# Carry rows of an adjacency made for four chunks at a time

## What was changed

The carry rows of four chunks (16 sub-chunks) are written by one pair of VectorE operations, ahead of the one-hots of the first of the four. They lie behind the one-hots in the unused end of `rings`, in two places used in turn, and the two `carry` buffers are gone. So that the place in `carry` is known when the program is written, VectorE and TensorE go through this stage in a loop of eight chunks a turn, with four chunks ahead of it and eight behind it written out; ScalarE and the DMA queue keep the loop of two. `hot_ready` is now signalled by the last one-hot operation.

```diff
--- before.py
+++ after.py
@@ -14,6 +14,7 @@
 SUB = 3
 SUBS = ALL // SUB
 PER = ECH // SUB
+CARRY = 4
 TILES = 812
 CH = 14
 CHUNKS = TILES // CH
@@ -107,6 +108,10 @@
         hot_h = [rings[:, s * HOT_H:(s + 1) * HOT_H].bitcast(bf16).rearrange("p (j h e) -> p j h e", h=P, e=2) for s in range(2)]
         hot_l = [rings[:, 2 * HOT_H + s * HOT_L:2 * HOT_H + (s + 1) * HOT_L].bitcast(bf16)
                  .rearrange("p (j m e) -> p j m e", m=LS * WIN, e=2) for s in range(2)]
+        at = 2 * (HOT_H + HOT_L)
+        CW_ALL = CARRY * PER * LS // 2
+        carry = [rings[:, at + s * CW_ALL:at + (s + 1) * CW_ALL].bitcast(bf16).rearrange("p (u l) -> p u l", l=LS) for s in range(2)]
+        assert at + 2 * CW_ALL <= rings.shape[1]
         dst_f, src_f, l_f, rel_f, base_f = (rings[:, k * ALL:(k + 1) * ALL] for k in range(5))
         gw1_blocks = rings[:, 5 * ALL:5 * ALL + GROUP * FEAT]
         slot_matrix = rings[0:CH + 1, 5 * ALL + GROUP * FEAT:5 * ALL + GROUP * FEAT + SLOTS]
@@ -125,7 +130,6 @@
         parts = parts_all.rearrange("p (k t f) -> p k t f", k=3, f=FEAT)
         gcn_parts = parts_all.rearrange("p (t k f) -> p t k f", k=3, f=FEAT)
 
-        carry = [sb(f"carry{s}", [P, PER, LS], bf16) for s in range(2)]
         gidx = sb("gidx", [P, ALL], i32)
         src_h = sb("src_h", [P, ALL], bf16)
         key_ln = sb("key_ln", [P, ALL], bf16)
@@ -296,6 +300,15 @@
             for c in range(ECHUNKS - 2, ECHUNKS):
                 step(c, c % 2, c // 2 + 1)
 
+        def steps_of_eight(eng, step):
+            for c in range(4):
+                step(c, c % 2, c // 2 + 1, c % 4, 0)
+            with nc.Fori(0, (ECHUNKS - 4) // 8 - 1, engines=[eng.engine], hint_back_edge=True) as i:
+                for k in range(4, 12):
+                    step(i * 8 + k, k % 2, i * 4 + (k // 2 + 1), k % 4, k // 4 % 2)
+            for c in range(ECHUNKS - 8, ECHUNKS):
+                step(c, c % 2, c // 2 + 1, c % 4, c // 4 % 2)
+
         def pairs_until(g, c):
             return c * PAIRS + g * (CHUNKS * PAIRS)
 
@@ -660,20 +673,25 @@
             def of_two(row, c):
                 return row[:, ds(c * ECH, ECH)].rearrange("p (j o e) -> p j o e", o=1, e=2)
 
-            def make_hot(c, s, m):
+            def make_carry(c, p):
+                subs = CARRY * PER
+                mine = carry_key[:, ds(c * PER, subs)].rearrange("p (k o) -> p k o", o=1)
+                nc.vector.tensor_tensor(carry[p][:, :, 0:NT], mine.to_broadcast([P, subs, NT]),
+                                        iota[:, 0:NT].rearrange("p (o l) -> p o l", o=1).to_broadcast([P, subs, NT]), ALU.is_equal)
+                nc.vector.tensor_scalar(carry[p][:, :, NT:LS], mine, float(NT), None, ALU.is_lt)
+
+            def make_hot(c, s, m, k, p):
                 if later(c, 2):
                     dve.wait_ge(hot_freed, c - 1)
+                if k == 0:
+                    make_carry(c, p)
                 pairs, in_l = ECH // 2, NT * WIN
                 nc.vector.tensor_tensor(hot_h[s], iota_h2.to_broadcast([P, pairs, P, 2]),
                                         of_two(src_h, c).to_broadcast([P, pairs, P, 2]), ALU.is_equal)
                 nc.vector.tensor_tensor(hot_l[s][:, :, 0:in_l, :], iota_l2[:, :, 0:in_l, :].to_broadcast([P, pairs, in_l, 2]),
                                         of_two(key_ln, c).to_broadcast([P, pairs, in_l, 2]), ALU.is_equal)
                 nc.vector.tensor_tensor(hot_l[s][:, :, in_l:LS * WIN, :], iota_l2[:, :, 0:WIN, :].to_broadcast([P, pairs, WIN, 2]),
-                                        of_two(rel, c).to_broadcast([P, pairs, WIN, 2]), ALU.is_equal)
-                mine = carry_key[:, ds(c * PER, PER)].rearrange("p (k o) -> p k o", o=1)
-                nc.vector.tensor_tensor(carry[s][:, :, 0:NT], mine.to_broadcast([P, PER, NT]),
-                                        iota[:, 0:NT].rearrange("p (o l) -> p o l", o=1).to_broadcast([P, PER, NT]), ALU.is_equal)
-                nc.vector.tensor_scalar(carry[s][:, :, NT:LS], mine, float(NT), None, ALU.is_lt).then_inc(hot_ready, 1)
+                                        of_two(rel, c).to_broadcast([P, pairs, WIN, 2]), ALU.is_equal).then_inc(hot_ready, 1)
 
             def relu_hidden(c, s, m):
                 dve.wait_ge(mlp_done, c + 1)
@@ -681,8 +699,8 @@
                     dve.wait_ge(hidden_stored[s], m * 16 - 16)
                 nc.vector.tensor_scalar(fresh[s], mlp_bank[s][:, 0:EW], 0.0, None, ALU.max).then_inc(hidden_ready, 1)
 
-            def edge_step(c, s, m):
-                make_hot(c, s, m)
+            def edge_step(c, s, m, k, p):
+                make_hot(c, s, m, k, p)
                 if later(c, 1):
                     relu_hidden(c - 1, 1 - s, m + s - 1)
 
@@ -812,7 +830,7 @@
                     link(nc.vector.tensor_tensor(gate_h[:, :, 0:32], gate_h[:, :, 0:32], over_nodes(bih[:, 0:32], NT), ALU.add))
                 with dve.If(general < 1):
                     if ph == DEG:
-                        steps_of_two(dve, edge_step)
+                        steps_of_eight(dve, edge_step)
                         relu_hidden(ECHUNKS - 1, 1, ECHUNKS // 2)
                         dve.wait_ge(adj_kept, SUBS)
                         nc.vector.memset(adj[:, :, FAR:AC], 0.0).then_inc(tail_zero, 1)
@@ -981,7 +999,7 @@
                 for h in range(2):
                     edge_mlp(c, s, h)
 
-            def adjacency(c, s, m):
+            def adjacency(c, s, m, k, p):
                 _, at = nc.values_load_multi_w_load_instructions(
                     offs[0:1, ds(c * (PER * 2), PER * 2)], engines=[pe.engine], min_val=0, max_val=W - WIN,
                     skip_runtime_bounds_check_because=SORTED)
@@ -992,7 +1010,7 @@
                     first = isinstance(c, int) and c == 0 and u == 0
                     if not first:
                         behind = hot_h[1 - s][:, ECH // 2 - 1, :, 1] if u == 0 else hot_h[s][:, (u * SUB - 1) // 2, :, (u * SUB - 1) % 2]
-                        last = mm(adj_sum[u][:, :, 0:1], behind, carry[s][:, u, :], start=True, stop=False, skip_group_check=True)
+                        last = mm(adj_sum[u][:, :, 0:1], behind, carry[p][:, k * PER + u, :], start=True, stop=False, skip_group_check=True)
                         if u == 0:
                             last.then_inc(hot_freed, 1)
                     for j in range(SUB):
@@ -1112,7 +1130,7 @@
                               ).then_inc(gates_done, 1)
                 with pe.If(general < 1):
                     if ph == DEG:
-                        steps_of_two(pe, adjacency)
+                        steps_of_eight(pe, adjacency)
                         pe.wait_ge(tail_zero, 1)
                         for t in range(NT):
                             last = mm(count_bank[:, t:t + 1], adj[:, NT, t * P:(t + 1) * P], ones_half[:, :], start=True, stop=True)
```

## What the kernel has to compute

```python
def gcn_conv(x, src, dst, W, b):
    loop = jnp.arange(n, dtype=src.dtype)
    s = jnp.concatenate([src, loop])
    d = jnp.concatenate([dst, loop])
    deg = jax.ops.segment_sum(jnp.ones_like(d, dtype=x.dtype), d, num_segments=n)
    dinv = jnp.where(deg > 0, jax.lax.rsqrt(deg), 0.0)
    norm = dinv[s] * dinv[d]
    h = x @ W
    msg = h[s] * norm[:, None]
    out = jax.ops.segment_sum(msg, d, num_segments=n)
    return out + b
```

## The kernel as it stood

| what | value |
|---|---|
| median of 3 runs | 1228.55 us (1228.31 to 1229.84) |
| profiled execution | 1227.3 us, its span 1225.5 us |
| PE busy | 1063.2 us (87%) |
| DVE (VectorE) busy | 1053.2 us (86%) |
| ACT (ScalarE) busy | 577.8 us (47%) |
| POOL (GpSimd) busy | 610.2 us (50%) |
| stretch 150 to 200 us: PE, DVE, ACT busy | 40.78, 46.36, 34.71 us |

### Profiler output for the unedited kernel

How to read it: one execution, slowest core, us unless ns; L and a number is a source line. 1 busy time by engine, 2 the same in 40 slices (tenths; PEclk the granted TensorE clock), 3 DMA queues, 4 the chain that set the end, 5 groups by cost and what they waited for, 6 DMA issues and landing times.

```text
span 1225.5 us, 63603 instructions
## 1 busy us (share of the span) xinstructions
PE 1063.2 (87%) x25186; PEld 954.6 (78%) x25187; DVE 1053.2 (86%) x1782; ACT 577.8 (47%) x1110; POOL 610.2 (50%) x642
## 2 busy tenths in 40 slices
PE   1888888766799999999999995899999999999984
PEld 1655655566688899999899885798999899989973
DVE  8899999753799999999999993888989999999973
ACT  0677767600444554455454442344455455445531
POOL 0000000000677777777777730777777777777720
PEclk9999899977799999999999995899999999999995
DMA  2222222210333332233233320333233223323300
GB/s 69 72 90 90 90 90 90 86 51 16 106 77 77 80 82 73 73 85 78 73 81 81 73 57 14 85 76 76 73 80 83 73 76 85 73 73 84 79 14 7
DMA packets 74222, 88.53 MB, mean 72 GB/s; under 512 B 17639, under 2 KB 58656, under 8 KB 74144
## 3 DMA queue, kind: packets, MB, share of 16 engines
q1 hardware_dynamic: 53728, 82.15, 21.9%
q0 software_dynamic: 20416, 5.27, 4.9%
HBM read 72.75 MB, written 14.60 MB: 71 GB/s over the span
## 4 chain that ended last, share of the span: by engine, by line
PE 65%; DVE 3%; issue 3%; ACT 0%; DVEq 0%; ACTq 0%
PE psum L1026 41%; PE psum L1043 13%; PE psum L1058 4%; PE psum L1048 2%; PE psum L1167 2%; PE psum L1079 1%; PE psum L1063 1%; PE psum L1072 1%; DVE arena L731 1%; DVE arena L736 1%; DVE arena L757 1%; PE psum L952 0%; DVEq L690 0%; DVE arena L916 0%; PE psum L959 0%
## 5 line engine op out<-in xcount | busy, mean ns | idle before, releaser
L431 POOL DMA_INDIRECT arena<-table_dram,gidx x638 | 610.0, 956 | 563.3 <-DMA table_dram<-rings 356.6
L1026 PE MATMUL psum<-rings,arena 128*128 128x208 bf16 (+1 forms) x5916 | 531.2, 250 | 8.8 <-DVE arena L704 5.1
L1026 PEld LDWEIGHTS psum<-rings,arena 128*128 128x128 bf16 x5916 | 504.5, 98 | 24.6 <-issue 16.4
L731 DVE TENSOR_TENSOR arena<-psum,arena 128x416 f32<-128x416 f32 x522 | 265.6, 560 | 30.0 <-PE psum L1026 23.4
L736 DVE TENSOR_REDUCE arena<-arena 128x128 f32<-128x1664 f32 x116 | 231.4, 1995 | 4.0
L757 DVE TENSOR_TENSOR arena<-arena,psum 128x1344 f32<-128x1344 f32 x116 | 180.2, 1554 | 23.7 <-ACT psum L474 17.2
L1043 PE MATMUL psum<-arena 128*32 128x24 f32 x12992 | 174.2, 193 | 16.2 <-DVE arena L757 4.9
L458 ACT ACTIVATE arena<-psum 128x416 f32 x272 | 146.8, 540 | 61.7 <-ACT arena L458 39.0
L1043 PEld LDWEIGHTS psum<-arena 128*32 128x32 f32 x12992 | 145.2, 109 | 36.9 <-issue 25.2
L480 ACT ACTIVATE arena<-psum 128x420 f32<-128x420 f32 x116 | 60.4, 520 | 232.8 <-PE psum L1048 232.8
L504 ACT ACTIVATE arena<-arena,ones 128x1024 bf16<-128x1024 f16 x116 | 139.4, 1202 | 18.4 <-PE psum L1026 5.7
(11 more groups left out here) (152 smaller groups left out, 841.8 us busy)
## 6 DMA issues: line engine op xcount, KB each, us to landing
arena<-hidden_dram SPq DMA_DIRECT2D x116, 224.0 KB
arena<-keys_dram SPq DMA_DIRECT2D x58, 288.0 KB
arena<-keys_dram SPq DMA_DIRECT2D x58, 256.0 KB
hidden_dram<-fresh SPq DMA_DIRECT2D x68, 192.0 KB, 1.9
arena<-table_dram,gidx POOLq DMA_INDIRECT x638
edges_sb<-in_edge_t SPq DMA_DIRECT2D x68, 78.0 KB
table_dram<-rings SPq DMA_DIRECT2D x4, 200.0 KB, 1.9
fresh<-in_dst SPq DMA_DIRECT2D x1, 408.0 KB
```

The lines of the kernel that those rows point to most:

```text
L431: pool.indirect_dma_start(out=xsrc[c % 4][:, j, :], out_offset=None, in_=rows[ph], in_offset=bass.IndirectOffsetOnAxis(ap=gidx[:, t:t + 1] ...
L731: nc.vector.tensor_tensor(picked[:, j:j + m, :, :], pick_bank[j // 2][:, 0:m * LOWS * FEAT].rearrange("p (j b f) -> p j f b", j=m, f=FEAT) ...
L1026: last = mm(pick_bank[j // 2][:, at:at + (t1 - t0) * FEAT], key_hot[s][:, a * EC + j * P:a * EC + (j + 1) * P], parts[:, k, t0:t1, :], sta ...
```

## Forecast, written ahead of the run

It took VectorE as nearly the bound of the adjacency stretch, ScalarE close behind. Counting 5 us from less VectorE work and 3 us from spared loop turns gave 1228.5 - 8 = 1220.5 us, range 1214 to 1227.

## On the chip

New time over old: 1.0066, so slower.

The changed kernel took 1233.21 us (median of 14 runs, 1230.24 to 1239.01), the kernel before 1225.76 us beside it (14 runs, 1221.01 to 1231.91). The ratio is 1.0066, with an interval of 1.0046 to 1.0087: the change made the kernel 0.7% slower, by 7.45 us. The profiled execution after took 1230.24 us, its span is 1228.4 us.

What follows compares the result with a forecast made beforehand.

Steps and rivals of the forecast that it cites:

- VectorE is nearly the bound, with ScalarE close behind: Adjacency stretch, 68 chunks of 3.07 us: VectorE's own work is about 2.78 us a chunk, ScalarE's 2.73 us.
- ScalarE's cap of 2.73 us a chunk: Adjacency stretch: ScalarE's evictions plus its waits for itself, 146.8 + 39.0 us over 68 chunks, cap the gain at 23 us.
- The first term: VectorE in the adjacency stretch: fewer carry operations save 0.42 us in four chunks, 7 us in 68; counted as 5 us.
- The second term: TensorE's and VectorE's adjacency loops turn 7 times, not 32: up to 5 us more gained, counted as 3 us.
- The way to the other side: Adjacency stretch: long VectorE chunk stalls TensorE, loop bodies wait for code; 17 stalls of 0.3 us, 1230 us; slower 0.05.
- Its second half: Adjacency stretch: the eight-fold loop bodies wait for their code; no size of its own, part of the 1230 us case.

## Review

### Why the prediction was wrong

**What made it slower, first.** ScalarE's chain of evictions sets the period of the 68 chunks, before (3.07 us) and after (3.19 us). At the start of every chunk it loads four numbers from SBUF into registers, and every second time its loop turns. The new kernel's VectorE and TensorE run in loops of eight chunks and got further ahead of ScalarE: the first sum of a chunk lay ready 1.15 us (median) before ScalarE's previous eviction ended, where it had been 0.57 us. ReLU and the store of its rows to HBM then came earlier against ScalarE's evictions (median issue 0.26 us ahead of a chunk's last eviction, with a loop turn behind it, where it was 0.08 us). A store as early as that makes ScalarE's register load take up to 0.59 us instead of 0.31 us, and so stretches ScalarE's gap at the border of the chunk from 0.54 to about 0.78 us. Of 54 loads in the middle of the stretch 36 were longer than 0.33 us, and 14 in the kernel before. With this store held back until the evictions were done, no load took more than 0.32 us, no gap was stretched, the period fell to 3.04 us and the ratio to the kernel before was 1.0022 (0.9997 to 1.0048), not 1.0066 (1.0046 to 1.0087). The rest is a single stop of TensorE for 3.1 us behind its longer loop, of which 1.9 us reached ScalarE.

**The step that failed** was the bound: "VectorE is nearly the bound, with ScalarE close behind", and ScalarE's cap of 2.73 us a chunk. The cap left out the 22.6 us of idle time that the profile puts down to ScalarE waiting for TensorE. They were no waits for TensorE: in chunks 6 to 59, where 18.9 us of them lie, the sum had been ready at least 0.17 us before ScalarE became idle. They were ScalarE's own loop turns and register loads, in the gaps with a turn 0.51 us up to the load's start, 0.31 us for the load and 0.24 us from its end to the next eviction, of which 0.52 us lie under the last eviction. These belong to its floor, and with them the floor is (146.8 + 61.7) / 68 = 3.07 us, the whole period. The proof is the run in which ScalarE too had a loop of eight and nothing else was changed from the new kernel: 1220.01 us, ratio 0.9940 to the kernel before, period 2.88 us. The Trainium skill, "DMA: Bandwidth & Descriptors", section "Latency and other measured facts", puts a floor of about 600 ns on a `tensor_load`. The trace does not agree: ScalarE's load of four registers took 305 ns at the least and 310 ns in the median of the kernel before, and only the longest, beside a store, came near 600 ns (577 ns).

**The first term, 7 us less work for VectorE,** was right in its mechanism and size. The operation on 400 elements took 573 ns, and the pair holds VectorE for 0.56 us (219.82 to 220.38 us in the trace) where 0.58 was expected. VectorE's busy time fell by more, 10.6 us, as its own loop turns were spared too: from the start of a ReLU to the next one-hots it took 0.60 us with a turn between and 0.47 us without one. The term was counted as 5 us on the path and was worth nothing there: VectorE's waits for TensorE rose from 19.3 to 36.8 us.

**The second term, the spared loop turns,** was right about TensorE and wrong about the path. TensorE starts a chunk 0.57 to 0.63 us after its edge matmuls when its loop turns and often 0.07 to 0.13 us after them when it does not, so each spared turn does give TensorE up to half a microsecond, where 0.2 us had been read for it. But the loops of eight without the carry change took 1237.25 us, ratio 1.0074: spared on an engine that isn't the bound, the turns gained nothing, moved the store and brought the stop behind the loop.

**The way to the other side** that was named, a longer VectorE chunk that stalls TensorE every fourth time, was not what happened: without that chunk the kernel was as slow. Its second half, loops that wait for their code, did occur, but once, with 3.1 us at the loop's end. Each of the five traced kernels with TensorE's loop of eight has such a stop of 3.1 to 3.9 us, put down to "issue", and none of the three with its loop of two has. The traces speak for a wait for code: in each of the five stops one 16 KB packet of the kind "instruction" is moved, it starts 0.65 to 1.5 us after the stop's begin, and TensorE goes on 1.3 to 1.5 us after its end. No run changed this alone, and the queue's rows do not name the engine that the packet is for. The Trainium skill, "Runtime: NRT & Kernel Launch", section "Instruction fetch mechanics", says that instructions are fetched in blocks of 16 KiB, 256 of them, and that a taken branch to a place outside the fetched window waits for its block. The trace agrees with the size of the block. It has the stop behind the loop's exit, though, and at the loop's six turns TensorE was idle for 0.58 to 0.64 us, mostly no longer than at a turn of the two-chunk loop. Why the exit and not the turns stays open.

**What stays open** is how the store delays the register load. Held or hastened, the store decides the gap, and the load of the edge features does not. The traces speak for the data in flight and against the issue on SyncE: the issue, 0.36 to 0.38 us long, was over at least 0.23 us before any of the lengthened loads began, while the store's packets start about 0.86 us after the issue, and all 170 lengthened loads were still running then. What a load and a packet contend for, no run tells.

### What to carry to other kernels

Add up one period of each engine from its own rows, gaps included, before a wait is believed: when the input was ready before the engine became idle, the gap is the engine's own work (register loads, branches) and belongs to its floor, whatever engine is named as releaser. In this kernel no gap of ScalarE in the chunks 6 to 59 was such a wait, so its 3.07 us a chunk were its floor, and the cure was to unroll the loop of that engine: with the loops of the two others unrolled already, it brought the kernel to 0.6% below the kernel before. That loop alone, in the kernel before, was not run. The sequencer's rows of one line tell what lies in such a gap and how long it takes. Here a faster neighbour of the bound engine gained nothing and cost something, because it shifted a DMA against the bound engine's small reads; holding that DMA behind the critical work took the stretch away.

### What the runs showed of the hardware that was not expected

ScalarE's load of four registers from SBUF takes up to 0.59 us instead of 0.31 us when it meets the packets of a store of 192 KB from SBUF to HBM. In chunks 6 to 59 of the eight traces there are 432 such loads. The 226 that had the store issued less than 0.56 us before their start, or after it, took 0.30 to 0.32 us; the 166 that had it issued 0.62 to 1.03 us before took 0.35 to 0.59 us; the 40 between took 0.31 to 0.35 us. The store's 128 packets run from 0.86 to 1.54 us after its issue (medians, kernel after), so the loads that grew are those that were still running when the packets began.

Seen from the start of the chunk's last eviction, a store issued more than 0.13 us ahead of it stretched the gap when a loop turn of ScalarE lay between, and more than 0.53 us ahead when none did. The 0.40 us between these bounds are the turn, which puts the load's start from 0.11 to 0.51 us. In the six kernels with ScalarE's loop of two whose store was not held, the bounds were the same within some 0.03 us: with a turn, at 0.10 us ahead the gap was 0.49 to 0.58 us, at 0.17 us ahead 0.74 to 0.79 us. So some 0.07 us less on SyncE's path to the store cost the kernel before 0.35% of its time (0.20 to 0.51%).

The load of the edge features, 78 KB from HBM into SBUF, lengthened none. Its issue moved from 0.1 to 0.6 us behind that start to 0.74 us or later without an effect, but its packets hardly ever ran during a register load: in two cases they did for the whole of it, without a store's, and the load took 0.31 us. That such a DMA never matters is not shown.
